# Head 0's staging: small writes of the last two batches, query loads on three queues, two value groups moved into head 0

**Profiler page.** How to read it: one execution, slowest core, us unless ns; L and a number is a source line. 1 busy time by engine, 2 the same in 40 slices (tenths; PEclk the granted TensorE clock), 3 DMA queues, 4 the chain that set the end, 5 groups by cost and what they waited for, 6 DMA issues and landing times.

```text
span 427.9 us, 18168 instructions
## 1 busy us (share of the span) xinstructions
PE 352.9 (82%) x7375; PEld 288.2 (67%) x7375; DVE 392.9 (92%) x566; ACT 264.1 (62%) x642; POOL 173.8 (41%) x215
## 2 busy tenths in 40 slices
PE   1877798795989788897888978889798897997793
PEld 1656575673868677686776867768686686872583
DVE  8879888469999999999999999999999999959795
ACT  1687464346567666666666666667666666644990
POOL 7444746449323505134151441505325053204462
PEclk9999899998999999999999999999999999999998
DMA  7004258565121322213132131322313233010002
GB/s 221 2 2 170 77 146 242 136 188 139 35 78 27 88 52 63 76 25 84 39 73 62 36 82 31 77 64 40 80 22 85 67 70 45 21 54 2 0 26 75
DMA packets 58854, 31.03 MB, mean 73 GB/s; under 512 B 35470, under 2 KB 57454, under 8 KB 58702
## 3 DMA queue, kind: packets, MB, share of 16 engines
q1 hardware_dynamic: 57470, 29.18, 26.5%
q0 software_dynamic: 672, 0.49, 0.8%
q10 hardware_dynamic: 672, 0.80, 0.7%
HBM read 19.44 MB, written 10.88 MB: 71 GB/s over the span
## 4 chain that ended last, share of the span: by engine, by line
DVE 57%; issue 20%; PE 13%; POOL 4%; ACT 3%; DVEq 1%; POOLq 0%; ACTq 0%
DVE pT L990 28%; DVE negmax L976 20%; PE pair L1178 3%; PE pair L1109 2%; DVE xh L797 2%; DVE sqsum L909 2%; PE pair L1062 1%; PE pair L1260 1%; DVE x L923 1%; POOL grs L523 1%; DVE stat L787 1%; PE pair L1302 1%; ACT v_rep L692 1%; POOL rs L491 1%; ACT v_rep L680 1%
## 5 line engine op out<-in xcount | busy, mean ns | idle before, releaser
L728 ACT ACTIVATE probs<-pair,negmax 128x512 f32<-128x512 f32 x256 | 173.9, 684 | 103.2 <-DVE negmax L976 103.2
L990 DVE STREAM_TRANSPOSE pT<-probs 128x1024 f32<-128x1024 f32 x128 | 158.7, 1240 | 0.5 <-ACT probs L728 0.4
L976 DVE TENSOR_REDUCE negmax<-pair 128x2 f32<-128x1024 f32 x128 | 153.8, 1201 | 4.7 <-PE pair L1233 4.7
L1216 PE MATMUL pair<-stage_k,stage_c 128*32 128x512 f16 x1024 | 115.3, 395 | 31.0 <-ACT probs L728 30.7
L1222 PE MATMUL pair<-stage_z,stage_q 128*32 128x512 f16 x1024 | 112.0, 381 | 0.0
L586 POOL TENSOR_TENSOR xh<-rowsum,xh 128x16 f32<-128x16 f32 x15 | 43.6, 2904 | 161.3 <-ACT probs L728 161.3
L1233 PE MATMUL pair<-stage_z,stage_q 128*32 128x222 f16 (+58 forms) x1024 | 102.3, 280 | 0.0
L1228 PE MATMUL pair<-stage_z,stage_q 128*32 128x488 f16 (+57 forms) x1024 | 98.4, 275 | 0.0
L1260 PE MATMUL pair<-pT,v_diag 128*32 128x128 f32 (+1 forms) x2176 | 90.2, 267 | 0.0
L1216 PEld LDWEIGHTS pair<-stage_k,stage_c 128*32 128x32 f16 x1024 | 51.4, 140 | 45.0 <-ACT probs L728 37.2
L1260 PEld LDWEIGHTS pair<-pT,v_diag 128*32 128x32 f32 x2176 | 69.2, 111 | 2.1
(11 more groups left out here) (121 smaller groups left out, 361.0 us busy)
## 6 DMA issues: line engine op xcount, KB each, us to landing
stage_z<-z_scratch SPq DMA_DIRECT2D x16, 254.0 KB
stage_q<-qs_scratch SPq DMA_DIRECT2D x116, 24.0 KB
qs_scratch<-pT SPq DMA_DIRECT2D x9, 256.0 KB, 2.6
stage_z<-z_scratch SPq DMA_DIRECT2D x16, 128.0 KB
kc_scratch<-pT SPq DMA_DIRECT2D x8, 256.0 KB, 4.5
stage_z<-z_scratch SPq DMA_DIRECT2D x16, 127.5 KB
stage_c<-qc_scratch SPq DMA_DIRECT2D x61, 32.0 KB
stage_k<-kc_scratch SPq DMA_DIRECT2D x15, 128.0 KB
```

Source lines behind the costliest of these rows:

```text
L728: nc.scalar.activation(probs[:, q % 6, :], score_pair(q // 2)[:, q % 2, :], ACT.Exp, bias=negmax[:, q % 8:q % 8 + 1], accum_out=rowsum[:, ...
L976: nc.vector.tensor_reduce(negmax[:, 2 * n % 8:2 * n % 8 + 2], score_pair(n)[:, :, :], AX.X, ALU.max, negate=True).then_inc(max_ready, 1)
L990: nc.vector.transpose(pT[:, par, 2 * n:2 * n + 2, :].rearrange("p a s -> p (a s)"), probs[:, 2 * n % 6:2 * n % 6 + 2, :].rearrange("p a s ...
L1216: mm(bank[32 * j:32 * j + 32, :], all_rows[:, 32 * j:32 * j + 32], stage_k[:, par, :], start=True, stop=False, skip_group_check=True)
```

**Starting point.**

- time, median of 3 runs: 429.36 us (428.95 to 430.28)
- time of the profiled execution, and its span: 429.73 us, 427.9 us
- busy: VectorE, TensorE, ScalarE, GpSimd: 392.9, 352.9, 264.1, 173.8 us
- chain that ended last: VectorE, TensorE: 57%, 13% of the span
- VectorE transposes (L990), row maxima (L976) in the chain: 28%, 20% of the span

**Reference program.**

```python
def reference(x, ...):
    x = x + 0.5 * ffn(layernorm(x))          # layernorm, ternary w1 (512), gelu, layernorm, ternary w2
    x = x + attention(layernorm(x))
    x = x + 0.5 * ffn(layernorm(x))
    return x

def attention(x):                             # B=4, S=512, H=16, P=8
    q, k, val = heads(x @ Wq + bq), heads(x @ Wk + bk), heads(x @ Wv + bv)
    pos = sinusoid(S, D) @ Wp + bp            # per head
    score = einsum(q + u, k) + relative_shift(einsum(q + v, pos))
    weights = softmax(score / sqrt(P))
    return (weights @ val) @ Wo + bo
```

**Modification.** SyncE writes of batches 2 and 3 only the query rows of heads 0 and 1 and the content rows of head 0 before head 0's loads; all other rows of these batches, and their keys, are written after these loads. The eight query loads of head 0 go out on three queues: two on SyncE, two on ScalarE, four on GpSimd. The last two value groups (14 and 15) are multiplied inside head 0, after score tiles 3 and 5, into the two banks of the pair that head 0 does not use, and ScalarE copies both. The value weights get a buffer of their own with one more load of 64 KB, since their old place lies in `pT`, which head 0 fills. GpSimd issues head 1's query loads before it spreads head 0's values, and adds the output bias after head 0's reciprocals. Six filler matmuls instead of ten stand before head 0.

```diff
-LOADS_EVEN = 10
+LOADS_EVEN = 8
-IDLE_FIRST, IDLE_ADD, IDLE_TURN = 10, 13, 8
+IDLE_FIRST, IDLE_ADD, IDLE_TURN = 6, 13, 8
+LATE = 2
+V_HEAD = {3: V_GROUPS - 2, 5: V_GROUPS - 1}
...
+        wv_own = sb("wv_own", [128, D])
...
         def v_bank(n):
 
+            if n >= V_GROUPS - 2:
+                return 4 + n % 2
...
-            return range(V_EARLY, V_GROUPS) if step - 1 in QK_STEPS else ()
+            return range(V_EARLY, V_GROUPS - 2) if step - 1 in QK_STEPS else ()
...
+            sp.dma_start(wv_own[:, :], wqkv_d[:, 2 * D:3 * D]).then_inc(wv_in, 16)
...
             for b in range(B - 1):
-
+                rows, done = (slice(0, D), q_out) if b < LATE else (slice(0, EARLY), q_first)
                 sp.wait_ge(q_high, 2 * b + 1)
-                write_queries(sp, b, 1, slice(0, D), q_out)
+                write_queries(sp, b, 1, rows, done)
                 sp.wait_ge(v_extended, 2 * b + 1)
-                write_queries(sp, b, 2, slice(0, D), q_out)
+                write_queries(sp, b, 2, rows, done)
                 sp.wait_ge(v_extended, 2 * b + 2)
-                write_queries(sp, b, 0, slice(0, D), q_out)
+                write_queries(sp, b, 0, rows, done)
                 sp.wait_ge(q_split, 2 * b + 2)
-                write_content(sp, b, 0, H, u_out[b])
-                if b < B - 2:
+                if b < LATE:
+                    write_content(sp, b, 0, H, u_out[b])
                     sp.wait_ge(k_split, b + 1)
                     write_keys(sp, b)
+                else:
+                    write_content(sp, b, 0, 1, u_first[b - LATE])
             sp.wait_ge(v_extended, 2 * B)
             write_queries(sp, B - 1, 0, slice(0, EARLY), q_first)
             sp.wait_ge(q_split, 2 * B)
-            write_content(sp, B - 1, 0, 1, u_first)
+            write_content(sp, B - 1, 0, 1, u_first[1])
             sp.wait_ge(k_split_last, 1)
             first_keys(sp, B - 1, staged[0])
-            sp.wait_ge(q_out, 16 * 3 * (B - 1))
-            sp.wait_ge(q_first, 16 * 3)
+            sp.wait_ge(q_out, 16 * 3 * LATE)
+            sp.wait_ge(q_first, 16 * 3 * (B - LATE))
             sp.wait_ge(stage_zero, 8)
-            stage_queries(sp, 0, 0, staged[0], range(4))
-            sp.wait_ge(u_first, 32)
+            stage_queries(sp, 0, 0, staged[0], range(2))
+            sp.wait_ge(u_first[1], 32)
             stage_content(sp, 0, 0, B - 1, staged[0])
 
             sp.wait_ge(staged[0], 16 * LOADS_EVEN)
             sp.wait_ge(k_split, B - 1)
-            write_keys(sp, B - 2)
-            for kind in range(3):
-                write_queries(sp, B - 1, kind, slice(EARLY, D), q_out)
-            write_content(sp, B - 1, 1, H, u_out[B - 1])
-            write_keys(sp, B - 1)
+            for b in range(LATE, B):
+                for kind in range(3):
+                    write_queries(sp, b, kind, slice(EARLY, D), q_out)
+            for b in range(LATE, B):
+                write_content(sp, b, 1, H, u_out[b])
+                write_keys(sp, b)
...
# gpsimd
-                        pool.wait_ge(u_out[b], 32)
+                        pool.wait_ge(u_out[b] if b < LATE else u_first[b - LATE], 32)
...
-            for par in range(2):
-                pool.wait_ge(v_copied[par], V_GROUPS // 2)
-            spread_v(0, 0)
             pool.wait_ge(q_out, 16 * 3 * B)
             stage_queries(pool, 1, 1, staged_second)
+            pool.wait_ge(v_copied[0], V_GROUPS // 2 + 1)
+            pool.wait_ge(v_copied[1], V_GROUPS // 2 - 1)
+            spread_v(0, 0)
             spread_v(1, 1)
...
# scalar
             ffn(0)
 
+            act.wait_ge(q_out, 16 * 3 * LATE)
+            act.wait_ge(q_first, 16 * 3 * (B - LATE))
+            act.wait_ge(stage_zero, 8)
+            stage_queries(act, 0, 0, staged_act, range(2, 4))
...
                 for q in range(NQ):
                     exp_tile(h, q)
+                    if h == 0 and q in V_HEAD:
+                        act.wait_ge(v_mm, V_HEAD[q] + 1)
+                        nc.scalar.activation(v_tiles(V_HEAD[q]), ps[v_bank(V_HEAD[q])], ACT.Copy)\
+                            .then_inc(v_copied[0], 1)
...
# tensor
             for par in range(2):
-                pe.wait_ge(v_copied[par], V_GROUPS // 2)
+                pe.wait_ge(v_copied[par], V_GROUPS // 2 - 1)
...
                     scores(h, par, q)
+                    if first and q in V_HEAD:
+                        v_product(V_HEAD[q])
...
             fill(6, IDLE_FIRST)
             pe.wait_ge(staged_pool, 16 * LOADS_POOL)
+            pe.wait_ge(staged_act, 16 * 2)
             head(0, 0, 16 * LOADS_EVEN, True)
```

More of the change, by code:

```diff
@@ L117, in macaron_kernel @@
         pTf = pT[:, :, :, :].rearrange("p a q s -> p (a q s)")
-        wq_sb, wk_sb, wv_sb, wp_sb = (pTf[:, 128 * n:128 * n + 128] for n in range(4))
+        wq_sb, wk_sb, wp_sb = (pTf[:, 128 * n:128 * n + 128] for n in (0, 1, 3))
         embT = pTf[:, 512:1024]
@@ L166, in macaron_kernel @@
         wo_in = sem("wo_in")
+        wv_in = sem("wv_in")
         step_ready = sem("step_ready")
@@ L216, in macaron_kernel @@
         q_first = sem("q_first")
-        u_first = sem("u_first")
+        u_first = [sem("u_first2"), sem("u_first3")]
+        staged_act = sem("staged_act")
         staged_pool = sem("staged_pool")
@@ L551, in _ @@
             pool.wait_ge(stage_zero, 8)
-            pool.wait_ge(q_out, 16 * 3 * (B - 1))
-            pool.wait_ge(q_first, 16 * 3)
+            pool.wait_ge(q_out, 16 * 3 * LATE)
+            pool.wait_ge(q_first, 16 * 3 * (B - LATE))
             stage_queries(pool, 0, 0, staged_pool, range(4, NI))
@@ L604, in _ @@
             widen_recip(0)
+            pool.wait_ge(bo_ready, 1)
+            for g in range(B):
+                part = x[:, 4 * g:4 * g + 4, :]
+                nc.gpsimd.tensor_tensor(part, part, rep_ap(bo_row, [(0, 4), (1, D)]), ALU.add)\
+                    .then_inc(x_bo, 1)
+            pool.wait_ge(x_bo, B)
             widen_recip(1)
@@ L1163, in v_product @@
                 if m == 0:
+                    pe.wait_ge(wv_in, 16)
                     pe.wait_ge(ff[0]["x_new"], 3 * 4)
@@ L1177, in v_product @@
                     for j in range(4):
-                        ins = mm(ps[v_bank(m)][32 * j:32 * j + 32, kq * D:(kq + 1) * D], tokens, wv_sb,
+                        ins = mm(ps[v_bank(m)][32 * j:32 * j + 32, kq * D:(kq + 1) * D], tokens, wv_own[:, :],
                                  start=True, stop=True, skip_group_check=True)
```

**Forecast.** The prediction took TensorE's path to head 0's first scores as the bound, with VectorE then running nearly without a gap. From 429.36 us it took 2.6 and added back 0.5, about 427.3 us, range 425.9 to 429.3 us.

**Effect.** The kernel needs nearly the same time, 0.25% less.

The changed kernel takes 428.32 us (median of 12 runs, 427.88 to 429.54) against 429.50 us for the kernel before in the same sessions: a ratio of 0.9975, 95% interval 0.9965 to 0.9986. That is 1.1 us faster. The forecast was 2.1 us, to 427.3 us, faster by over 0.3%; the interval reaches from 0.14% to 0.35%.

The account below looks back on a forecast made before the run.

Parts of the forecast that it names:

- Head 0 starts about 2.6 us earlier: Start of head 0: first scores start at 84.8 instead of 87.4 us, if the data is there.
- TensorE's path: Before head 0: value products, output-bias row, ten fillers, first scores; two groups take 1.7 to 2.0 us, four fillers 0.9 us.
- The loads of head 0 come about 3 us earlier: Before head 0: with small writes GpSimd's four query loads come about 3 us earlier; all loads land by 85 us.
- The two groups inside head 0 are free: Inside head 0: TensorE is ahead, and copies of about 0.6 us each fit ScalarE's idle 1.02 us before the exponential.
- The give-back of 0.5 us: At head 1: key load behind big writes lands at 101 to 102.5 us, TensorE could start at 101.5; 0.5 us subtracted.
- The feared way to a slower time: At head 1: write backlog holds it back 5 us, giving 431.5 us; slower by over 0.3% had chance 0.10.

**Why the prediction was wrong.**

**The main cause.** The change makes head 0 start 2.9 us earlier and gives back almost half of it at head 1, because head 1's content and keys wait for the big writes of two batches that now lie behind head 0's loads. TensorE waits until 102.27 us for them, at half clock from then on, and VectorE stands idle for 1.69 us there, where it had stood for 0.42 us. With head 1's data taken from small writes and from SBUF, so that it waits for no big write, the kernel took 426.47 us instead of 428.32 us, and the idle time was 0.20 us. (About 0.5 us of this gain, an estimate, is due to the clock, which fell a microsecond later in that trace.)

**Head 0 starts about 2.6 us earlier: right in size, wrong in what sets it, so the size is partly luck.** Measured were 2.88 us by the first row maximum. The prediction had TensorE's path end last and 2.6 us shorter, with 1.7 to 2.0 us for the two value groups and 0.9 us for four fillers. It became 4.4 us shorter (the fillers ended at 83.08 instead of 87.44 us), and the content load of batch 3 set the start, 1.43 us later. In the three other traces with the two groups inside head 0 a load was last as well, by 0.53 to 1.17 us. With the two groups put back before head 0 the start came 1.51 us later and the kernel still took 428.49 us. So the groups are worth 1.5 us at the start and nothing that the time shows at the end, as long as head 1's data is late.

**The loads of head 0 come about 3 us earlier: right.** GpSimd's query loads were issued at 79.31 instead of 82.16 us. The three queues are little of it: the eight loads were issued within 2.80 us (79.31 to 82.11) where two queues had needed 3.02 us for theirs (81.88 to 84.90). The Trainium skill says so in "DMA: Bandwidth & Descriptors", section "Issuing engines are not separate DMA queues": all issuing engines share the same 16 DMA engines, and only issue time is saved. The trace of the changed kernel agrees in so far as the gain is 0.2 us.

**The two groups inside head 0 are free: right.** Head 0 took 15.18 us from its first to its eighth row maximum, against 15.20 us before.

**The give-back of 0.5 us: the step that failed.** The mechanism was right, the term was mis-sized: it measured 1.27 us. The prediction had the keys land between 101 and 102.5 us and TensorE able to start head 1 at 101.5 us. By these times the keys are late by 1.0 us at most and by 0.25 us in the middle; for the 0.5 us it gave no working. The keys landed at 102.18 us, and ScalarE would have let TensorE start at about 101.2 us. (This is an estimate: 15.08 us lay between head 0's first row maximum and head 1's first scores in the kernel before and in the three other kernels where these scores waited for ScalarE.) So the lateness was 1.0 us, twice the 0.5 us. It cost 1.46 - 0.42 = 1.04 us at the first pair of tiles and 0.23 us at the second, and the prediction had no term for the second. TensorE idled for 4.05 us, its granted clock was 0.50 (1.2 GHz) from about 100.9 us on, the first two tiles took 2.9 us, and the next two 2.6 us, more than the 2.26 us that VectorE needs for them. The first two had run at half clock in the kernel before too (2.88 us). With 15 filler matmuls between head 0 and head 1 the clock stayed at 2.4 GHz in the trace and VectorE's idle at head 1 all but vanished, although the key load was issued as late. That kernel took 428.15 us, which is not to be told from no gain; so the share of the half clock in the 1.27 us stays open.

The Trainium skill describes this in "TensorE: Matmul & The Clock Gate", section "HAM oscillation — how this bites in real kernels": a wait for a transfer between groups of matmuls lets the clock drop, and the next group starts slow. This trace agrees: the granted clock fell from 1.00 to 0.50 during the wait, and a pair of tiles took 2.9 us instead of the 1.7 us that it took at the start of head 0. The late transfer was not needed for it, though: the clock fell at about 100.9 us, before ScalarE would have let TensorE start, and in the kernel before it fell within a wait of 3.02 us for ScalarE.

**The sum.** 2.9 us at the start less 1.3 us at head 1 leave 1.6 us, and the profiled executions differ by 1.5 us. The medians differ by 1.2 us, the ratio says 1.1 us (0.6 to 1.5 us). The forecast of 2.1 us lies outside that. The feared way to a slower time, head 1 held back by 5 us, was the right mechanism at a quarter of its size; with the prediction's own terms it comes to 429.36 - 2.6 + 5, about 431.8 us, and not to 431.5 us.

**What to carry to other kernels.**

When writes are moved behind a load to let it go first, find the next reader of those writes and ask when it will be due after the change: it is due earlier by all that the change gains. If a stage gets its first data from small writes, give the next stage its data from them too, and only then move other work out of the way; work moved off a path whose end is set by a later load bought nothing here. A wait that reaches TensorE should be priced with its clock as well: here a pair of tiles took 2.9 us at half clock and 1.7 us at full clock, and VectorE needed 2.26 us for it, so TensorE was the slower of the two only at half clock.

**What was not expected of the hardware.**

The start of head 0 differs between traces of kernels that issue the same transfers up to it: the changed kernel and the one with 15 filler matmuls between head 0 and head 1, alike up to the end of head 0, had their first row maximum at 86.17 and 86.46 us; the two kernels with head 1's data from small writes, alike up to there as well, at 85.60 and 86.94 us. The load that came last was a content load at 86.17 and 85.60 us and a query load in the other two. Each kernel has one trace, so it is not shown whether executions or programs differ; a single profile is not good for differences under about a microsecond in this stretch.

Idle time of TensorE of the same length dropped the clock in one kernel and not in another: 3.02 us without work between head 0 and head 1 left the granted clock at 1.00 with the value groups put back before head 0, while in the kernel before it fell to 0.50 at about 104 us, within an idle time of 3.02 us. First the run with the groups back:

```profile
103.00:104.00 1.00, 1.00 (x30) 0.82 (x24) 1.00 (x2) 0.29 (x2) 0.00 (x0) 1.00 0.47 169
```

In the kernel before:

```profile
103.00:104.00 1.00, 0.00 (x0) 0.00 (x0) 1.00 (x2) 0.79 (x3) 1.00 (x1) 0.98 0.54 171
104.00:105.00 1.00, 0.87 (x9) 0.47 (x13) 1.00 (x2) 0.66 (x2) 1.00 (x2) 0.50 0.51 136
```
